# Constants in order of use, a bias shift behind the last norm, and an expert loop written out

### What does this kernel compute?

```python
x = x + xattn(layernorm(x), ctx, ctx, wq, bq, wk, bk, wv, bv, wo, bo, time_decay)
src = layernorm(x)
q, k, v = split(src @ in_proj_w.T + in_proj_b)          # 16 heads of 8
attn = softmax(q k^T * scale); attn_out = (attn v) @ out_w.T + out_b
tok = ln(src + attn_out, ln1_g, ln1_b).reshape(-1, 128)
topv, topi = top_k(softmax(tok @ gate_w.T + gate_b), 2); topv /= topv.sum()
for e in range(8):
    h = relu(tok @ w1[e].T + b1[e]) @ w2[e].T + b2[e]    # 128 -> 512 -> 128
    moe_out += combine[:, e] * h
x = x + ln(tok + moe_out, ln2_g, ln2_b)
```

### Which lines change?

Constants are split into those that the first pass needs and those needed later, and x arrives in three pieces. The bias rows of the residual are made at the pipeline's start instead of before it. The dummy matmuls that keep TensorE busy ("keep_warm") are fewer at the openings of the two attentions, and 44 of them are put ahead of the experts. The b1 shift moves out of the last steps of the first attention to behind it, with four buffers instead of two. The expert loop is written out for 71 tiles, with 18 expert numbers or rows loaded at a time. VectorE takes three quarters of the residual's gain and shift, ahead of the expert loop. In the combine the small `shift` operation moves behind the second weighted sum. Cut to its core; in the expert steps that are left out only names change (`kp`, `t_` become `p`, `k`).

```diff
+AT_ONCE = 18
...
-NM += -NM % 4
...
-        def run_tiles(eng, count, behind, ahead, step):
-            for n in range(-ahead, 8):
-                step(n, n, False)
-            with eng.Fori(2, count // 4 - 1) as i:
-                for u in range(4):
-                    step(i * 4 + u, 8 + u, True)
-            for n in range(count - 4, count + behind):
-                step(n, n, False)
+        def run_tiles(count, behind, ahead, step):
+            for n in range(-ahead, count + behind):
+                step(n)
...
-        def load_experts(engine, t_, k, looping, experts):
-            if k % 4 == 0 if looping else k in (0, NM - 4):
-                behind = 2 if k else 0
-                values = load_values(engine, expert_of, t_ - behind, 6 if k else 8, N_EXP - 1,
+        def load_experts(engine, k, experts):
+            if 0 <= k < NM and k % AT_ONCE == 0:
+                values = load_values(engine, expert_of, k, min(AT_ONCE, NM - k), N_EXP - 1,
                                      "experts' numbers are counts of at most N_EXP - 1 terms that are 0 or 1")
-                experts.update((k - behind + n, value) for n, value in enumerate(values))
+                experts.update((k + n, value) for n, value in enumerate(values))
 
         def live(k, phase):
             return 0 <= k - phase * NT < NT
...
+        def b1_shift(e):
+            return (ps_s, ps_pt)[e // 2 % 2][:, F * (e % 2):F * (e % 2 + 1)]
...
-            sp.dma_start(shapes[:, :], t["shapes"]).then_inc(const_in, 16)
-            sp.dma_start(w_t[:, :, :], t["weights"]).then_inc(weights_in, 16)
             x_v = t["x"].rearrange("b s d -> (b s) d").rearrange("(n p) d -> p n d", p=P)
+
+            def x_tiles(n):
+                g = slice(X_TILES[n], X_TILES[n + 1])
+                sp.dma_start(x_all[:, g, 0, 0:D], x_v[:, g, :]).then_inc(x_in[n], 16)
+
+            x_tiles(0)
+            sp.dma_start(w_t[:, 0:4, :], t["weights"][:, 0:4, :]).then_inc(weights_in, 16)
             b1_v = t["b1"].rearrange("e f -> (e f)")
...
+                if phase == 0 and k == -3:
+                    x_tiles(1)
...
-            act.dma_start(x_all[:, 0:8, 0, 0:D], t["x"].rearrange("b s d -> (b s) d").rearrange("(n p) d -> p n d", p=P)[:, 0:8, :]).then_inc(x_in0, 16)
+            act.dma_start(shapes[:, 0:EARLY], t["shapes"][:, 0:EARLY]).then_inc(const_in, 16)
             act.dma_start(columns[:, :], t["columns"]).then_inc(const_in, 16)
             act.dma_start(td[:, :], t["time_decay"].broadcast_to([P, 1])).then_inc(const_in, 16)
-            act.dma_start(rows[:, :, :], t["rows"].unsqueeze(0).broadcast_to([P, 6, D])).then_inc(const_in, 16)
-            act.dma_start(bias_g[:, :], t["gate_b"].unsqueeze(0).broadcast_to([P, N_EXP])).then_inc(const_in, 16)
-            act.dma_start(gate_t[:, :], t["gate_w"]).then_inc(const_in, 16)
+            act.dma_start(rows[:, 0:2, :], t["rows"][0:2, :].unsqueeze(0).broadcast_to([P, 2, D])).then_inc(const_in, 16)
+            act.dma_start(w_t[:, 4:8, :], t["weights"][:, 4:8, :]).then_inc(late_in, 16)
+            act.dma_start(rows[:, 2:6, :], t["rows"][2:6, :].unsqueeze(0).broadcast_to([P, 4, D])).then_inc(late_in, 16)
+            act.dma_start(shapes[:, EARLY:], t["shapes"][:, EARLY:]).then_inc(late_in, 16)
+            act.dma_start(bias_g[:, :], t["gate_b"].unsqueeze(0).broadcast_to([P, N_EXP])).then_inc(late_in, 16)
+            act.dma_start(gate_t[:, :], t["gate_w"]).then_inc(late_in, 16)
             act.dma_start(b2_wide[:, :, :], t["b2"].unsqueeze(0).broadcast_to([P, N_EXP, D])).then_inc(const2_in, 16)
...
-            pool.wait_ge(prep, 3)
-            nc.gpsimd.tensor_copy(x_all[:, :, :, D:D + 1], result_at.rearrange("p (c n o) -> p n c o", c=TOP, o=1)).then_inc(moe["at_ready"], 1)
-            pool.wait_ge(row_ready, 1)
+            pool.wait_ge(prep, 1)
...
+                    if q == NT - 4:
+                        pool.sem_inc(moe["last_rows"], 1)
...
+            pool.wait_ge(late_in, 16 * LATER)
+            nc.gpsimd.tensor_copy(x_all[:, :, :, D:D + 1], result_at.rearrange("p (c n o) -> p n c o", c=TOP, o=1)).then_inc(moe["at_ready"], 1)
+            pool.wait_ge(moe["at_ready"], 1)
             run_attention(1, step)
...
-            for n in range(4):
-                x = x_all[:, 8 * n:8 * n + 8, 0, 0:D]
-                nc.gpsimd.tensor_tensor(x, x, ln1[:, 0:1, :].broadcast_to([P, 8, D]), ALU.mult).then_inc(moe["x_gain"], 1)
-                pool.wait_ge(moe["x_gain"], n + 1)
-                nc.gpsimd.tensor_tensor(x, x, ln1[:, 1:2, :].broadcast_to([P, 8, D]), ALU.add).then_inc(moe["x_beta"], 1)
...
+            x = x_all[:, 24:NT, 0, 0:D]
+            nc.gpsimd.tensor_tensor(x, x, ln1[:, 0:1, :].broadcast_to([P, 8, D]), ALU.mult).then_inc(moe["x_gain_last"], 1)
+            pool.wait_ge(moe["x_gain_last"], 1)
+            nc.gpsimd.tensor_tensor(x, x, ln1[:, 1:2, :].broadcast_to([P, 8, D]), ALU.add).then_inc(moe["x_beta"], 1)
...
+            dve.wait_ge(x_in[0], 16)
+
+            def constants():
+                dve.wait_ge(const_in, 16 * CONSTANTS)
+                nc.vector.tensor_scalar(decay[:, :], dist[:, :], td[:, :], -ROOT, ALU.mult, ALU.mult).then_inc(prep, 1)
...
+            def bias_rows():
+                dve.wait_ge(row_done, 2)
+                nc.vector.tensor_tensor(row_add[:, :, :], ps_o[:, 0:2 * D].rearrange("p (a b) -> p a b", a=2), bias_o[:, :, :], ALU.add).then_inc(row_ready, 1)
...
+                if phase == 0 and k == -4:
+                    constants()
+                if phase == 0 and k == 0:
+                    bias_rows()
...
-                if phase == 0 and NT <= k < NT + N_EXP // 2:
-                    if k == NT:
-                        dve.wait_ge(const2_in, 16 * (NT + 1))
-                    for e in (2 * (k - NT), 2 * (k - NT) + 1):
-                        dve.wait_ge(moe["b1_done"], e + 1)
-                        v.tensor_tensor(b1_wide[:, e, :], ps_s[:, F * (e % 2):F * (e % 2 + 1)], b1_wide[:, e, :], ALU.add).then_inc(moe["b1_ready"], 1)
-
             run_attention(0, step)
+            dve.wait_ge(const2_in, 16 * (NT + 1))
+            for e in range(N_EXP):
+                dve.wait_ge(moe["b1_done"], e + 1)
+                v.tensor_tensor(b1_wide[:, e, :], b1_shift(e), b1_wide[:, e, :], ALU.add).then_inc(moe["b1_ready"], 1)
+            dve.wait_ge(late_in, 16 * LATER)
...
+            for n in range(3):
+                dve.wait_ge(packed_out[n], 2 * 16 * NT // 4)
+                x = x_all[:, 8 * n:8 * n + 8, 0, 0:D]
+                v.tensor_tensor(x, x, ln1[:, 0:1, :].broadcast_to([P, 8, D]), ALU.mult).then_inc(moe["x_gain"], 1)
+                dve.wait_ge(moe["x_gain"], n + 1)
+                v.tensor_tensor(x, x, ln1[:, 1:2, :].broadcast_to([P, 8, D]), ALU.add).then_inc(moe["x_beta"], 1)
...
-                if g >= 1:
-                    shift(g - 1)
                 for p in tiles:
                     dve.wait_ge(moe["z_part"], p + 1)
                     v.scalar_tensor_tensor(out=x_all[:, p, 0, 0:D], in0=got[g % 4][:, 1, p % COMBINE, :], scalar=share[:, 1, p:p + 1], in1=x_all[:, p, 0, 0:D],
                                            op0=ALU.mult, op1=ALU.add).then_inc(moe["z_ready"], 1)
+                if g >= 1:
+                    shift(g - 1)
...
-            keep_warm(ps_in, 20)
+            keep_warm(ps_in, 22)
...
+            def shift_b1():
+                pe.wait_ge(att["scores_read"], NT)
+                pe.wait_ge(att["pt_ready"], NT)
+                pe.wait_ge(moe["w_lo_ready"], NT // 2)
+                pe.wait_ge(moe["ln1_b_ready"], 2)
+                for e in range(N_EXP):
+                    if e >= 4:
+                        pe.wait_ge(moe["b1_ready"], e - 3)
+                    nc.tensor.matmul(b1_shift(e), ln1_b_wide[:, 1, :], w1_split[:, e, :, 0, :], start=True, stop=False)
+                    nc.tensor.matmul(b1_shift(e), ln1_b_wide[:, 0, :], w1_split[:, e, :, 1, :], start=False, stop=False)
+                    nc.tensor.matmul(b1_shift(e), ln1_b_wide[:, 0, :], w1_split[:, e, :, 0, :], start=False, stop=True).then_inc(moe["b1_done"], 1)
...
+                    if p == NT:
+                        pe.wait_ge(moe["b1_ready"], N_EXP)
...
-                if (NT - 3 if phase else -3) <= k < phase * NT + 2:
-                    keep_warm(ps_o, 6)
...
-                if phase == 0 and k == NT + 3:
-                    pe.wait_ge(att["v_ready"], 2 * NT)
-                    keep_warm(ps_in, 12)
+                if -3 <= k - phase * NT <= 0:
+                    keep_warm(ps_o if phase else ps_pt, 3)
+                if phase == 0 and k == -1:
+                    bias_rows()
 
             run_attention(0, step)
+            shift_b1()
+            pe.wait_ge(zero_ready, 3)
             run_attention(1, step)
 
             pe.wait_ge(moe["w_lo_ready"], NT)
             pe.wait_ge(moe["tiles_known"], 1)
+            pe.wait_ge(moe["last_rows"], 1)
+            keep_warm(ps_s, 44)
...
```

(107 more changed lines are left out.)

118 lines of the change are left out of this document (44 added, 74 removed).

### What did one profiled run look like?

The page is one execution under the profiler, slowest core; times in us unless marked ns, Lnnn a source line. Parts: engine busy times, 40 slices in busy tenths (PEclk is TensorE's granted clock), DMA queues, the critical chain, the costliest instruction groups (busy, mean ns, idle before and its releaser), DMA issues.

```text
span 664.6 us, 18905 instructions
## 1 busy us (share of the span) xinstructions
PE 514.2 (77%) x6132; PEld 427.6 (64%) x6133; DVE 504.8 (76%) x1434; ACT 371.4 (56%) x818; POOL 348.9 (53%) x438
## 2 busy tenths in 40 slices
PE   4999999999668999999999500888898898893000
PEld 4877777777557777787787400677787787882000
DVE  2588898889543788899999581787787887874884
ACT  1598999999513788888887400333443444440221
POOL 2278988898620012176555877933433433432564
PEclk8899999999988999999999755889999999997555
DMA  4531322333210000011111162011211111114432
GB/s 153 139 75 49 90 81 83 87 81 87 82 27 13 2 10 19 14 47 42 43 39 40 60 189 75 22 53 48 59 48 52 55 48 55 52 48 123 116 99 61
DMA packets 60663, 42.65 MB, mean 64 GB/s; under 512 B 7472, under 2 KB 56624, under 8 KB 60592
## 3 DMA queue, kind: packets, MB, share of 16 engines
q1 hardware_dynamic: 54204, 31.23, 18.0%
q0 software_dynamic: 4352, 8.95, 4.1%
q10 hardware_dynamic: 2036, 1.52, 0.7%
HBM read 23.29 MB, written 14.20 MB: 56 GB/s over the span
## 4 chain that ended last, share of the span: by engine, by line
PE 41%; DVE 8%; ACT 7%; issue 6%; POOL 4%; DMA 3%; ACTq 0%; DVEq 0%; SPq 0%; POOLq 0%
PE ps_s L954 5%; PE ps_pt L1048 5%; PE ps_pt L1131 4%; ACT prob L409 4%; PE ps_s L1121 3%; PE ps_y L1147 3%; PE ps_o L1147 3%; PE ps_s L1122 2%; PE ps_s L1123 2%; DVE x_all L916 2%; PE ps_y L1146 2%; PE ps_o L1146 2%; POOL packed L536 2%; PE ps_in L1112 2%; ACT tok_t L397 2%
## 5 line engine op out<-in xcount | busy, mean ns | idle before, releaser
L564 POOL DMA_INDIRECT results<-probt,xs_place x72 | 69.0, 958 | 108.0 <-DVE probt L893 103.7
L536 POOL DMA_INDIRECT packed<-x_all,slot_u x64 | 65.4, 1022 | 50.3 <-DMA x_all<-x_all 34.6
L1048 PE MATMUL ps_pt<-shapes,prob 128*128 128x128 f32 x512 | 78.3, 277 | 8.2 <-ACT prob L409 5.9
L464 ACT ACTIVATE x_hi<-ps_in,columns 128x128 fp32r<-128x128 f32 x72 | 32.9, 457 | 80.1 <-PE ps_in L1112 80.1
L1031 PE MATMUL ps_o<-vb,probt 128*64 128x18 f32 x2048 | 71.4, 212 | 7.4 <-DVE res L696 4.1
L470 ACT ACTIVATE h_hi<-ps_pt 128x512 fp32r<-128x512 f32 x72 | 43.0, 597 | 55.9 <-PE ps_pt L1131 55.9
L1031 PEld LDWEIGHTS ps_o<-vb,probt 128*64 128x64 f32 x2048 | 65.0, 138 | 13.9 <-DVE res L696 5.4
L409 ACT ACTIVATE prob<-prob 128x1024 f32<-128x1024 f32 x64 | 67.9, 1062 | 7.9 <-POOL prob L544 7.8
L544 POOL TENSOR_TENSOR prob<-prob,neg_max 128x1024 f32<-128x1024 f32 x32 | 60.8, 1901 | 21.4 <-DVE neg_max L777 21.4
L954 PE MATMUL ps_s<-kx,q_sb 64*64 64x256 f32 x1024 | 70.0, 389 | 0.7 <-DVE prob L780 0.6
L377 ACT ACTIVATE probt<-ps_pt 128x1024 f32<-128x1024 f32 x64 | 65.5, 1024 | 8.2 <-PE ps_pt L1048 6.8
(11 more groups left out here) (163 smaller groups left out, 1378.1 us busy)
## 6 DMA issues: line engine op xcount, KB each, us to landing
xs<-packed SPq DMA_DIRECT2D x72, 64.5 KB, 1.8
w_given<-in_expert_w SPq DMA_DIRECT2D x32, 128.0 KB, 2.3
ctx_in<-in_ctx SPq DMA_DIRECT2D x32, 64.0 KB, 3.0
b_wide<-in_b SPq DMA_DIRECT2D x32, 64.0 KB, 3.2
scratch<-res SPq DMA_DIRECT2D x32, 64.0 KB, 2.4
x_all<-x_all SPq DMA_DIRECT2D x32, 64.0 KB, 1.8
src_all<-scratch SPq DMA_DIRECT2D x8, 256.0 KB, 5.9
prob<-results SPq DMA_DIRECT2D x8, 256.0 KB, 3.7
```

The source lines that it names most:

```text
L536: nc.gpsimd.indirect_dma_start(out=packed, out_offset=bass.IndirectOffsetOnAxis(ap=slot_u[:, c, q:q + 1], axis=0), in_=x_all[:, q, c, :], ...
L564: nc.gpsimd.indirect_dma_start(out=results, out_offset=bass.IndirectOffsetOnAxis(ap=xs_place[:, kp % 4, :], axis=0), in_=y_sb[:, kp % 4, : ...
L1048: m = nc.tensor.transpose(ps_pt[:, h * P:(h + 1) * P], prob[:, p % 2, 2 * h:2 * h + 2, :], ident[:, :])
```

### What were the times without the change?

| | us |
|---|---|
| median of 3 runs | 668.52 |
| profiled execution, its own time | 666.53 |
| span of that execution's records | 664.6 |
| TensorE busy in the span | 514.2 (77%) |
| VectorE busy | 504.8 (76%) |
| ScalarE busy | 371.4 (56%) |
| GpSimd busy | 348.9 (53%) |

### What was predicted before the run?

The kernel was taken as stages with their own limits, the expert stage bound by TensorE at 2.18 us a tile; 9 + 8 + 14 + 2 + 1 + 4 = 38 us off 668.5, about 631, predicted as 633 us, 620 to 648.

### Did it help?

Change in run time: -5.5%.

The changed kernel takes 631.07 us, the median of 4 runs (627.75 to 633.31). The kernel before took 668.07 us beside it (665.89 to 668.63, 4 runs). The ratio is 0.9454, with a 95% interval of 0.9414 to 0.9494, so 37.0 us are gone. The profiled execution of the changed kernel is the longest of its four (633.31 us); the two traces therefore differ by 33.1 us only (664.6 to 631.5).

What follows compares the result with a forecast made beforehand.

Steps and rivals of the forecast that it cites:

- Opening: Kernel's start: first normalised tile about 7 us sooner with x and early constants first, 2 more from fewer dummies; 9 us.
- the 2 us forecast from fewer dummies: Opening: 2 us more gained from fewer dummy matmuls, on top of about 7 us from earlier data.
- Hand-over: Between the attentions: shift behind the norms fills TensorE's 4.21 us transfer wait, half the dummies go; 8 us.
- Turns against loads: Expert stage: fifteen loop turns, 21 us, replaced by three loads of 18 numbers, 7 us in all; 14 us gained.
- a turn's 1.40 us: Expert loop: four tiles take 10.12 us, not 8.72; the loop's turn costs 1.40 us, within which a load of six fits.
- One tile fewer: Expert stage: one tile less to compute on TensorE saves 2.2 us.
- Ahead of the experts: Before experts: warm-up and shorter GpSimd work give about 4 us; six VectorE operations beside the last token scatters cost 3.
- Combine: Combine stage: VectorE waits 6.2 us in all for GpSimd's root; moving the shift hides about 4 us.
- The way in which it would have ended slower: Both openings at TensorE's lower clock, loads of 18 as dear as turns: near 672 us; chance of slower 0.02.

### Why the time was right and half of its terms were not

The forecast was 633 us, and 631.07 was measured. The change removes waits in four stages, and that is the main cause: by the traces of before and after, the expert stage gave 14.4 us, the hand-over between the attentions 8.75, the combine 7.5 and the opening 5.9; the scatters gave back 2.8 us and the kernel's tail 2.0. TensorE's busy time stayed the same (514.2 and 515.7 us). The terms were off in both directions and made up for each other: the loads of 18 took back twice what was allowed for them, and the combine gave almost twice what was forecast. That the sum came out within 2 us is in part luck.

- **Opening, forecast 9 us, measured 5.9.** The step that failed was that x and the constants would be there as soon as they were put first. The first normalised tile came 4.2 us sooner, not 7, because the constants still landed at 7.50 us and the second piece of x (384 KB, 7.7 us from issue to landing) held VectorE until 10.41 us. In four traces of this opening the first tile starts later by as much as that piece lands later (10.59 to 12.10 us for 7.2 to 8.8 us from issue to landing), so the 5.9 us are uncertain by about 2. From the first tile to the first scores 1.7 us were gained, near the 2 us forecast from fewer dummies; this was not tried alone.
- **Hand-over, forecast 8 us, measured 8.75 (6.1 until attention 2's first transpose, 2.65 behind it).** The size was right, and the reason for the larger part was not. The shift was to fill TensorE's 4.21 us of waiting for a transfer, and half of the dummies were to go. What held the stage was earlier: the shift's first addition waited 5.57 us for b1's rows, whose last piece was issued only at 179.44 us, and the last norms stood behind it in VectorE's order. With nothing but b1's rows loaded earlier, the old kernel fell from 667.15 to 661.11 us; the stretch from the last scores to the first transpose became 4.6 us shorter although TensorE waited 4.42 us for the transfer as before, and 1.0 us was lost again behind it. In the changed kernel the shift does fill the wait, of which 0.92 us are left, but that leaves it only the other 1.5 us of the 6.1: the shift's 24 matmuls themselves take 8 us there, 178.99 to 187.03, half of them at the lower clock (granted 0.51 over 178 to 184 us). The 2.65 us fit the forecast's fewer dummies, three groups with 2.7 us of TensorE's time instead of 5.9. Neither of these was tried alone.
- **Turns against loads, forecast 14 us, measured 7.8.** The turns were sized rightly (21 forecast, 22.8 measured). Mis-sized were the three loads of 18 values: at most 4.2 us each and 7 in all were forecast, from a load of six that fits in a turn's 1.40 us; TensorE lost 7.26, 1.11 and 5.78 us round them, 14.15 together. The loads that started at values 18 and 54 took 4.33 and 4.17 us, the one at 36 only 1.67. TensorE idled 3.17 us for the first of them, and then ran at 1.2 GHz for a while (granted clock 0.50 over 447.3 to 452 us). With 16 values at a time, so that every load starts at a multiple of four, the kernel took 620.24 us. The limit taken for a load, that it would not cost more than a turn, was no limit: it left the count of values and their start out.
- **What a turn costs.** The 1.40 us were read as the loop's. With the loads of six put back and no loop, four tiles took 9.65 us (10.12 in the loop, 8.68 undisturbed): two thirds of a turn's cost came with its register load, one third with the rest of the turn, the branch among it. That kernel took 633.94 us, so the written-out stage gained almost nothing by larger loads with these starts.
- **One tile fewer, forecast 2.2 us:** a tile's undisturbed 2.17 us, as read.
- **Ahead of the experts, forecast 4 us and 3 given back; measured 4.6 and 2.8.** The 4 us were laid to the 44 dummies and to shorter GpSimd work in front of its first scatters. The dummies gave nothing that shows: without them the kernel took 632.68 us, a difference that the runs do not resolve, and the way from the first tile to the fifth the same 9.0 us. They end 8.36 us before the first rows, and TensorE is at its lower clock again when these come (granted 0.50 over 401 to 406 us). The other reason held: eight operations on the residual kept GpSimd from its first scatter of results until 429.50 us, and VectorE waited 3.0 us for it (0.2 after, where two such operations are left and end at 402.11 us). With TensorE's low clock behind that wait, 4.4 of the stage's first 4.95 us lay there. Of the 2.8 us given back, 2.0 are two token scatters that took 1.97 and 1.96 us instead of 0.96 among VectorE's six new operations, as forecast, though two more scatters beside these took 0.95 and 0.96. The other 0.8 come behind the last scatter, which the forecast did not see: SyncE's first load there has 18 rows and takes 1.42 us, where it had eight and took 0.54; with 16 rows it took 0.99 us, and the first transpose came 0.5 us sooner after the last scatter. The shorter GpSimd work and the six operations were not tried alone.
- **Combine, forecast 4 us, measured 7.5.** The wait for GpSimd's root went from 6.2 to 1.5 us, 4.7 us as reasoned. The forecast left out that VectorE's operations also change places against GpSimd's long ones: in two groups the shift and the second sum now take 5.47 us instead of 6.36, about 3 us over the combine, and this is the likely rest of the 7.5. With this move alone the old kernel took 658.71 us, and its combine was 7.7 us shorter.
- **Not foreseen:** 2.0 us lost at the very end, where SyncE waits 3.5 us for TensorE's queue instead of 1.5; all four traces with the written-out stage show it, and its cause stays open. The 1.0 us gained inside the first attention lies within what traces of the same code differ by.

The way in which it would have ended slower asked for a low clock through both openings and loads as dear as the turns. The loads did come to 14.15 us of the turns' 22.8, and the clock did fall behind two of them. In the openings it was higher with fewer dummies, not lower: granted 0.91 over 1 to 19 us against 0.79 over 1 to 25 before, and 1.00 against 0.79 at the start of the second attention.

### What carries over to other kernels?

Register loads from a table are worth a look by themselves: choose the batch so that each starts at a multiple of four values, since here that was worth 10.8 us, more than writing out the loop saved beside its loads (15 turns of 0.47 us). When a stage hands over late, look on the in-order engine for what stands at the head of its queue and since when its data was on the way; the wait that comes last in the chain may only be the end of that. Dummy matmuls that end 8.36 us ahead of the real work gave nothing that could be measured; whether some that run until it starts would pay was not tried.

### What did the hardware show that was not expected?

A register load's time goes by where it starts, not only by its length. On TensorE's queue, 16 values from a multiple of 16 took 1.15 to 1.29 us (0.07 to 0.08 us each), 18 from value 0 or 36 took 1.79 and 1.67, and 8 from 0 took 0.79; 18 from value 18 took 4.33 us (0.24 each), 17 from 54 took 4.17, and six from a start that leaves remainder 2 when divided by four took 1.47 to 1.59 (0.25 each). SyncE shows it too: eight values from 0 took 0.54 us, four from a start with remainder 3 took 0.86 to 0.88. A good start alone is not enough, since seven values from 64 took 1.13 us on TensorE and three from 8 took 0.68 on SyncE; this would fit if only whole fours went fast. That the border is one of 16 bytes, four values, is inferred from these starts; a remainder of 1, or six values from a multiple of four, was not tried. The Trainium skill, "Runtime: NRT & Kernel Launch", section "Instruction fetch mechanics", gives about 200 ns a register even for bulk loads, where the page speaks of loads from HBM around a launch; these tables lie in SBUF. The slow starts here come near it (0.24 us each), the others do not (0.07 to 0.10), and for these loads the measurement decides.

TensorE's clock fell behind an idle time of 3.17 us in the middle of dense work: transposes of 0.27 us took 0.45 us, and the granted clock was 0.50 over 447.3 to 452 us, 1.2 GHz, after 1.00 (2.4 GHz) over 436 to 442. Where the idle time was 0.24 us, it stayed at 1.00.

VectorE's shift of 128 x 4 elements took 0.15 to 0.17 us alone and 1.13 or 1.14 us where a GpSimd operation on 128 x 512 elements overlapped it; then it ended within 0.04 us of that operation's end (603.22 and 603.19 us in the group shown). The Trainium skill, "SBUF — State Buffer", section "SBUF: two separate sides", says that the two engines share a pair of ports that one of them holds for a whole instruction, on VectorE's side, among others, an instruction with two inputs from SBUF, as the shift has. These rows agree with it; no run isolated it. GpSimd's scatters beside VectorE's long operations do not settle it: two took 1.97 and 1.96 us, and two 0.95 and 0.96.
